# LoRA stage in the scan's block: twelve tiles prepared beside the last scan batch, the last rows kept on chip

**Profiler page.** The page is one execution under the profiler, slowest core; times in us unless marked ns, Lnnn a source line. Parts: engine busy times, 40 slices in busy tenths (PEclk is TensorE's granted clock), DMA queues, the critical chain, the costliest instruction groups (busy, mean ns, idle before and its releaser), DMA issues. The chain is left out here.

```text
span 1782.0 us, 21465 instructions
## 1 busy us (share of the span) xinstructions
PE 1642.1 (92%) x6226; PEld 1100.4 (62%) x6226; DVE 1469.1 (82%) x2166; ACT 987.1 (55%) x2090; POOL 896.2 (50%) x685
## 2 busy tenths in 40 slices
PE   8999999999998789999999999999999999674896
PEld 3445444444545578777777777787687777442742
DVE  4778887778886489999999899999899998993545
ACT  3234333333443378787786786886786886551300
POOL 1111211111131377777787777777777777872111
PEclk9999999999999999999999999999999999998898
DMA  8000000100010220300202102103003003002101
GB/s 321 24 13 31 23 19 18 36 19 18 22 29 16 75 97 1 119 1 21 111 1 96 37 1 96 36 1 129 4 1 131 1 1 119 1 1 103 65 30 65
DMA packets 40004, 85.95 MB, mean 48 GB/s; under 512 B 8336, under 2 KB 9616, under 8 KB 39888
## 3 DMA queue, kind: packets, MB, share of 16 engines
q1 hardware_dynamic: 39888, 84.60, 13.7%
HBM read 71.75 MB, written 12.85 MB: 47 GB/s over the span
## 5 line engine op out<-in xcount | busy, mean ns | idle before, releaser
L1305 POOL TENSOR_TENSOR c_state<-c_dtx,c_B_all 128x1024 f32<-128x1024 f32 x256 | 599.3, 2356 | 86.5 <-PE c_y L1569 75.8
L1509 DVE TENSOR_TENSOR_SCAN c_decay<-c_decay,c_state 128x1024 f32<-128x1024 f32 x256 | 586.5, 2291 | 46.7 <-ACT c_decay L1377 32.5
L1569 PE MATMUL c_y<-c_state,c_ident 128*128 128x256 f32 x2048 | 491.5, 384 | 35.1 <-DVE c_state L1511 33.4
L1377 ACT ACTIVATE c_decay<-c_dt,c_A_neg 128x256 f32<-128x256 f32 x1024 | 425.1, 463 | 148.0 <-DVE c_state L1511 132.3
L1569 PEld LDWEIGHTS c_y<-c_state,c_ident 128*128 128x128 f32 x2048 | 387.2, 192 | 120.1 <-DVE c_state L1511 39.5
L1511 DVE TENSOR_TENSOR c_state<-c_decay,c_C_all 128x1024 f32<-128x1024 f32 x256 | 313.4, 1224 | 8.8
L1601 PE MATMUL c_front<-c_xnT,c_in_proj 128*128 128x256 f32 x992 | 238.1, 387 | 9.8 <-ACT c_xc L1439 9.8
L1601 PEld LDWEIGHTS c_front<-c_xnT,c_in_proj 128*128 128x128 f32 x992 | 185.4, 191 | 50.8 <-issue 15.0
L822 PE MATMUL a_down_bank<-a_w_down,a_actT 128*128 128x512 f32 x352 | 162.7, 612 | 4.3 <-ACT a_actT L709 4.3
L320 POOL TENSOR_TENSOR a_rstd<-a_var_eps,a_minus_half 128x3 f32<-128x3 f32 x22 | 18.8, 854 | 272.5 <-DVEq L548 223.1
L779 PE MATMUL a_mm<-a_w_up,a_xnT 128*128 128x512 f32 (+1 forms) x384 | 155.1, 554 | 0.0
(11 more groups left out here) (254 smaller groups left out, 1838.4 us busy)
## 6 DMA issues: line engine op xcount, KB each, us to landing
c_B_all<-bc_rows SPq DMA_DIRECT2D x32, 512.0 KB, 6.9
c_C_all<-bc_rows SPq DMA_DIRECT2D x32, 512.0 KB, 7.7
a_x_in<-x SPq DMA_DIRECT2D x16, 256.0 KB, 2.7
c_in_proj<-in_proj SPq DMA_DIRECT2D x2, 2048.0 KB, 15.2
a_x_res<-x SPq DMA_DIRECT2D x16, 256.0 KB, 2.7
x_after_router<-a_x_out SPq DMA_DIRECT2D x16, 256.0 KB, 2.1
c_x_in<-x_after_router SPq DMA_DIRECT2D x8, 512.0 KB, 4.0
c_x_res<-x_after_router SPq DMA_DIRECT2D x8, 512.0 KB, 3.7
```

What stands on the lines that cost most here:

```text
L1305: X.tensor_tensor(state[:, g, :].rearrange("p (n l) -> p n l", n=GN), a, B_all[:, parity, g * GN:(g + 1) * GN, :], ALU.mult).then_inc(inpu ...
L1377: last = A.activation(decay[g % 2][:, n, :], dt[:, j % 2, :], ACT.Exp, scale=A_neg[:, j, g * GN + n:g * GN + n + 1])
L1509: V.tensor_tensor_scan(hidden, hidden, state[:, g, :], 0.0, ALU.mult, ALU.add).then_inc(scanned, 1)
L1569: last = T_.matmul(y_bank[j % 2][:, 0:L], ident[:], state[:, g, n * L:(n + 1) * L], start=(g == 0 and n == 0), stop=(g == G - 1 and n == G ...
```

**Old kernel.**

- median of 3 runs: 1785.92 us (1783.07 to 1790.91)
- profiled execution, own time: 1784.1 us
- span of that execution in the trace: 1782.0 us
- granted TensorE clock, mean: 0.98
- PE busy: 1642.1 us (92%)
- DVE busy: 1469.1 us (82%)
- ACT busy: 987.1 us (55%)
- POOL busy: 896.2 us (50%)

**Computes.**

```python
# third: selective scan, per batch of 256 rows
proj = h @ in_proj_w;  x, z = split(proj)
xc = silu(conv4(x));  dt, B, C = projections of xc, normalised
for t: state = exp(dt_t * A) * state + dt_t * B_t * x_t;  y_t = sum_n(state * C_t)
f = ((y + D * xc) * silu(z)) @ out_proj_w

# fourth: gated LoRA, over all 2048 rows
h = relu(layernorm(xf @ gw1.T + gb1) * ln_gamma + ln_beta)
gates = h @ gw2.T + gb2                      # 8 experts, best 2, softmax of the two
counts = how many rows chose each expert     # an expert over its capacity gives nothing
f = xf @ weight.T + sum_e w_e * (xf @ lora_A[e]) @ lora_B[e] / 16
```

**Change tried.** Both stages now issue into one block, and each engine's LoRA tasks are part of the scan's slot plan.

- Each batch of the scan takes the row statistics of its result itself: VectorE after the residual add (slots 11 and 30), with a small ScalarE copy into a table.
- The rows of the last two batches (four tiles) are added straight into the LoRA stage's `x_all` and are neither stored nor loaded.
- In the last scan batch the other twelve tiles are loaded, normalised (on ScalarE, no longer on VectorE), turned, moved and projected, one tile in every two slots, through one PSUM bank.
- After the last batch only four tiles are left to prepare. The remaining weights are loaded after the last row statistics.

```diff
@@ selective_scan
-        8: [("x_first", 1)], 9: [("dt", 4), ("x", 1), ("y", 1), ("out_apply", 0)],
-        10: [("conv_first", 1)], 11: [("conv", 1)], 12: [("x_first", 2)],
+        8: [("x_first", 1)], 11: [("conv", 1), ("out_stat", 0)], 9: [("dt", 4), ("x", 1), ("y", 1), ("out_apply", 0)],
+        10: [("conv_first", 1)], 12: [("x_first", 2)],
...
-        30: [("z_first", 3), ("z", 3), ("out_store", 0)], 
+        30: [("z_first", 3), ("z", 3), ("out_store", 0), ("out_stat", 1)], 
...
+    ROWS = 2 * (BATCHES - 2)
+    PLAN[0] += [("rows_load", 0), ("rows_stats", 0)]
+    PLAN[1] += [("rows_shift", 0)]
+    for t in range(ROWS):
+        PLAN[2 * t + 4] += [("rows_norm", t)]
+        PLAN[2 * t + 5] += [("rows_turn", t)]
+        PLAN[2 * t + 6] += [("rows_side", t)]
...
-    BEHIND = {"act": {"turn": 1, "x": 1, "z": 1, "conv": 1, "ssm": 2, "ssm_mean": 2, "dt": 1},
+    BEHIND = {"act": {"turn": 1, "x": 1, "z": 1, "conv": 1, "ssm": 2, "ssm_mean": 2, "dt": 1,
+                      "rows_turn": 1, "rows_side": 1},
...
+    def rows_out(b, k):
+        return stage.x_all[:, b * TC + k, :] if isinstance(b, int) and b >= BATCHES - 2 else x_res[:, k, :]
...
         def out_store(t, n):
             b, _ = t
+            if isinstance(b, int) and b >= BATCHES - 2:
+                return
...
-            rows = shaped(k, x_res[:, k, :])
-            X.tensor_tensor(rows, normed(k), rows, ALU.add).then_inc(x_ready, 1)
+            X.tensor_tensor(shaped(k, rows_out(b, k)), normed(k), shaped(k, x_res[:, k, :]), ALU.add).then_inc(x_ready, 1)
...
+        def out_stat(t, k):          # ScalarE
+            act.wait_ge(rows_stat_ready, b * TC + k + 1)
+            A.copy(stage.rows_mean_var(b * TC + k), rows_stat).then_inc(rows_stat_moved, 1)
...
+        def out_stat(t, k):          # VectorE
+            dve.wait_ge(x_ready, b * TC + k + 1)
+            after(V.bn_stats(stat6[:], rows_out(b, k)))
+            wait(dve, rows_stat_moved, b * TC + k)
+            after(V.bn_aggr(rows_stat, stat6[:]))
+            dve.sem_inc(rows_stat_ready, 1)
@@ gated_lora
+    BESIDE = TILES - 4
+    PARTS = ((0, BESIDE), (BESIDE, BESIDE + 2), (BESIDE + 2, BESIDE + 3), (BESIDE + 3, TILES))
...
+        def normalise(t):            # ScalarE
+            wait(act, turned, t - 1)
+            act.wait_ge(shift_ready, 1 + sum(t >= first for first, _ in PARTS[1:]))
+            A.activation(xn[:, t % 2, :], x_all[:, t, :], ACT.Identity, bias=shift[:, t:t + 1], scale=rstd[:, t:t + 1])\
+                .then_inc(xn_ready, 1)
...
+        def turn(t):                 # TensorE
+            pe.wait_ge(xn_ready, t + 1)
+            if t < BESIDE:
+                bank = out_bank[0]
+                wait(pe, side_moved, t)
+            else:
+                bank = turn_bank[t % 2]
                 wait(pe, xnT_ready, t - 1)
...
+        def rest():                  # TensorE
+            pe.wait_ge(*before.weighed)
+            turn(BESIDE)
+            for t in range(BESIDE, TILES):
                 if t + 1 < TILES:
                     turn(t + 1)
                 side(t)
...
+            pe.wait_ge(*before.done)
             for t in range(3):
                 main(t)
```

More of the change, by code:

```diff
@@ L928, in load, with selective_scan @@
                 .then_inc(loaded, 16)
-def selective_scan(nc, ctx, io, before, projection, x_in_dram, x_out_dram):
+def selective_scan(nc, ctx, space, io, before, projection, x_in_dram, x_out_dram):
     BATCHES, L, H = x_in_dram.shape
@@ L1038, in selective_scan @@
     stat6 = sb("stat6", [P, 6])
-    mean_var = sb("mean_var", [P, TC, 2])
-    rstd = sb("rstd", [P, TC])
-    shift = sb("shift", [P, TC])
     out_stats = sb("out_stats", [P, 8])
+    in_stats = sb("in_stats", [P, 16])
+    mean_var = in_stats[:, 0:4].rearrange("p (k s) -> p k s", k=TC)
+    rstd, shift = (in_stats[:, c:c + TC] for c in (6, 8))
+    ln_eps, rows_stat = in_stats[:, 10:12], in_stats[:, 12:14]
     norm_w, rms_eps = rows_w[:, 0:1], rows_w[:, 1:2]
@@ L1045, in selective_scan @@
     out_rstd, out_shift = out_stats[:, 3:4], out_stats[:, 4:5]
[L1046 to L1049, removed]
+    front_bank = space.enter_context(nc.psum_tensor("c_front", [P, 512], F32))
+    back_bank = space.enter_context(nc.psum_tensor("c_back", [P, 512], F32))
+    y_bank = [space.enter_context(nc.psum_tensor(f"c_y{j}", [P, 512], F32)) for j in range(2)]
+    decay = [space.enter_context(nc.psum_tensor(f"c_decay{j}", [P, GN, L], F32)) for j in range(2)]
     out_proj_in, small_in, A_in = sem("out_proj_in"), sem("small_in"), sem("A_in")
@@ L1091, in selective_scan @@
     ALL = range(SLOTS)
+    class Stage:
+        pass
+    stage = Stage()
     class Batches:
@@ L1114, in one @@
                         continue
-                    if name.startswith("out") or (name == "y" and n < 0):
+                    if name.startswith("rows"):
+                        batch, there = now, itself and isinstance(now[0], int) and now[0] == BATCHES - 1
+                    elif name.startswith("out") or (name == "y" and n < 0):
                         batch, there = before, previous
@@ L1253, in out @@
                 src = of(x_in_b, b)
-                wait(sp, stored, b * 16)
+                if isinstance(b, int) and b == BATCHES - 1:
+                    sp.wait_ge(x_ready, b * TC)
+                else:
+                    wait(sp, stored, b * 16)
+                    sp.sem_inc(pace, 1)
+                    wait(sp, rows_stat_ready, b * TC)
                 sp.sem_inc(pace, 1)
@@ L1550, in out @@
             dve.sem_inc(stats_out, 1)
+        def out_stat(t, k):
+            b, _ = t
+            dve.wait_ge(x_ready, b * TC + k + 1)
+            dve.sem_inc(pace, 1)
+            after(V.bn_stats(stat6[:], rows_out(b, k)))
+            wait(dve, rows_stat_moved, b * TC + k)
+            dve.sem_inc(pace, 1)
+            after(V.bn_aggr(rows_stat, stat6[:]))
+            dve.sem_inc(rows_stat_ready, 1)
         return Batches("dve", dve, main, {
+            "out_stat": out_stat,
             "norm": norm, "ssm_apply": ssm_apply,
@@ L1683, in tensor, with gated_lora @@
             "out_part": lambda t, n: out(t, n // 4, n % 4), "out": lambda t, k: out(t, k, 3)})
-    class Stage:
-        pass
-    stage = Stage()
+    stage.ident, stage.mean_var = ident, rows_mean_var
+    stage.rows_mean_var = lambda t: rows_mean_var[:, t, :] if isinstance(t, int) else \
+        rows_mean_var[:, bass.ds(t, 1), :].rearrange("p o n -> p (o n)")
+    stage.projected = (front_done, BATCHES * NF)
+    stage.weighed_but_last = (weighed, (BATCHES - 1) * DC * G)
+    stage.gated_but_last = (y_ready, (BATCHES - 1) * DC)
+    stage.weighed = (weighed, BATCHES * DC * G)
+    stage.summed = (summed, BATCHES * DC * G)
+    stage.rows_stored = (stored, 16 * (BATCHES - 2))
+    stage.rows_stat_moved = rows_stat_moved
+    stage.done = (rows_stat_moved, BATCHES * TC)
     stage.sync, stage.gpsimd, stage.vector, stage.scalar, stage.tensor = sync, gpsimd, vector, scalar, tensor
     return stage
-def gated_lora(nc, io, x_in_dram, x_out_dram):
+def gated_lora(nc, ctx, io, before, x_in_dram, x_out_dram):
     tokens, H = x_in_dram.shape
@@ L1714, in gated_lora @@
     assert TILES % 2 == 0 and TILES * E * 2 <= 512
[L1716 to L1806, removed]
-                    sp.dma_start(side_w[:, :, cols], io[name].rearrange("(c p) o -> p c o", p=P)).then_inc(side_in, 16)
-            for j in range(LOADS):
-                if j == 1:
-                    load_side_weights()
-                sp.dma_start(x_all[:, j * step:(j + 1) * step, :], x_in_t[:, j * step:(j + 1) * step, :])\
-                    .then_inc(x_loaded[j], 16)
@@ new lines, in sb, with bank, sem, turned_tiles @@
+    def sb(name, shape, dt=F32):
+        return ctx.enter_context(nc.sbuf_tensor("d_" + name, shape, dt))
+    def bank(name):
+        return ctx.enter_context(nc.psum_tensor("d_" + name, [P, 512], F32))
+    def sem(name):
+        return ctx.enter_context(nc.semaphore("d_" + name))
+    def turned_tiles(name):
+        return sb(name, [P, TILES // 2, HC, P])
+    x_all = sb("x_all", [P, TILES, H])
+    xnT_first = turned_tiles("xnT_first")
+    hid = sb("hid", [P, TILES, HID])
+    hid2 = sb("hid2", [P, TILES, HID])
@@ new lines, in gated_lora @@
+    out_normed = sb("out_normed", [P, OUT])
+    xn = sb("xn", [P, 2, H])
+    lora_B = sb("lora_B", [ER, OUT])
+    hidT = sb("hidT", [HID, TILES, P])
+    ffn_w = sb("ffn_w", [P, HC, OUT])
+    sb("apart", [P, 2560])
+    xnT_second = turned_tiles("xnT_second")
+    sb("apart2", [P, 4096])
+    side_all = sb("side_all", [P, TILES, SIDE])
+    side_w = sb("side_w", [P, HC, SIDE])
+    minus_half = sb("minus_half", [P, TILES])
+    var_eps = sb("var_eps", [P, TILES])
+    rstd = sb("rstd", [P, TILES])
@@ new lines, in gated_lora @@
+    shift = sb("shift", [P, TILES])
+    sb("apart3", [P, 1024])
+    gw2 = sb("gw2", [HID, E])
+    rows = {name: sb(name, [P, n]) for name, n in
```

(293 more changed lines are left out.)

143 lines of the change are left out of this document (40 added, 103 removed).

**Predicted.** It took TensorE as full in earlier batches (70.00 of 70 us) and VectorE as pacing the last (39.29 of 40). Sum: 1785.9 - 33 + 4 + 3 + 4 = 1764 us, range 1754 to 1776.

**Effect.** Faster: a run takes 0.7% less time than it did.

| | before | after |
|---|---|---|
| median | 1786.64 us (6 runs) | 1774.69 us (1772.09 to 1776.69, 6 runs) |
| ratio | | 0.993, 95% interval 0.9918 to 0.9943 |
| profiled execution, own time | 1784.1 us | 1772.09 us |
| span in the trace | 1782.0 us | 1770.4 us |

A forecast was written before the change was run, and what follows sets the result against it.

The forecast's parts named there:

- The serial stretch: Last residual add to first main matmul: no trip through DRAM, four tiles left, 46.5 us becomes about 13, a gain of 33.
- The tiles beside the last batch: Last scan batch: twelve tiles fit on ScalarE on average, but decays come late where four softplus steps meet them; 4 us charged.
- The row statistics: Statistics on VectorE in the scan: 4 us over six earlier batches; batch 6's, paid in full in the last batch, with shift 3.
- most of the statistics hide: Batches before the last: TensorE full (70.00 of 70), VectorE has 5.9 us free per 70; 4 us over six batches.
- The 3 us for the last batch: Last scan batch: VectorE pays in full for the statistics of batch 6, with the shift about 3 us.
- The shift of the twelve tiles: VectorE in the last scan batch: counted together with the statistics of batch 6, about 3 us for both.
- The second pass stays as it is: LoRA stage from the first main matmul to the end: claimed unchanged, with no term in the sum.
- +11 for the scan: Scan: charges of 4 us for the tiles, 3 for the last batch's statistics with shift, 4 for statistics over six batches.
- The way to slower that it named: Last batch: one bank, four TensorE-ScalarE handovers a tile; 3 us per tile adds 36 instead of 4, 1796 us; slower 0.03.

**Why the time came out at 1774.7 and not at 1764.**

**The main cause.** The change takes 32.8 us out of the serial stretch between the last residual add of the scan and the first main matmul of the LoRA stage (46.5 to 13.7 us). It lengthens the scan by 16.7 us, mainly since the row statistics now stand on VectorE, which paces the scan, and wait there for GpSimd. With the second statistics of a batch one slot later, where the add has ended, the kernel took 1763.5 us and the scan was 6.3 shorter; with statistics over 16 columns of 512 it took 1764.9, the scan 6.0 shorter; with both 1759.2, the scan 9.5 shorter.

**The serial stretch: right.** The prediction took 33 us off this stretch, since about 13 would be left for the last statistics and four tiles; 13.7 were measured. Half of the gain is the twelve tiles: with them prepared after the scan this stretch took 29.7 us and the kernel 1789.2, no faster than before (ratio 1.0). The other 16.8 us, the trip through DRAM and the statistics in series, were gained in that run too, and the longer scan (1012.1 us instead of 994.0) ate them.

**The tiles beside the last batch: charged with 4 us, cost 0.0.** The prediction feared that ScalarE's decays come late where softplus and a tile meet in one slot. From slot 4 to slot 30 the last batch took 96.54 us with the tiles and 96.54 without them.

**The row statistics: the step that failed.** The prediction charged 4 us for the six batches between the first and the last (1 to 6 of 0 to 7), "most of the statistics hide", from TensorE being full and VectorE having 5.9 us free in 70. These six took 765.6 us instead of 752.4: 13.2 us, not 4. The 3 us for the last batch were right in size, 119.3 instead of 116.3. Two things were missed. First, an operation put on an in-order engine brings its wait with it: in slot 30 VectorE stood 3.29 us for an add that GpSimd makes behind an input product and a gate; six such waits make 19.7 us. Second, idle time of VectorE in the busy share is not free for any step at any place: of 36.4 us of new work and waiting, 19.2 were absorbed by idle time that had stood before the scans, and about half was paid. Taken away alone, wait and work were each worth about 6 us of the scan, and 9.5 together.

**The shift of the twelve tiles: underrated within the 3 us.** Next to two statistics it had about a microsecond there. VectorE, which makes this small step at the start of the last batch, waited 0.82 us for GpSimd's power (variances to the power of -1/2) and then took 2.18 us for 128 x 12 elements. Two slots later the same step took 0.56 us, and the first four slots of the last batch 15.8 us instead of 18.0.

**"The second pass stays as it is": 2.5 us off.** From the first main matmul on it takes 103.2 us instead of 100.7, and the stretch of the scan's last output projection 1.7 us longer than before; both were put at nothing. Windows of the trace give the granted clock as a share of full speed (the number after the five engines' busy times; start and end come first). Before, the last sums with the output projection, then the gates and the next main tile:

```profile
1614.62:1630.30 15.68, 15.68 (x40) 7.52 (x40) 1.36 (x3) 1.66 (x5) 1.99 (x2) 1.00 0.05 19
...
1694.73:1703.80 9.07, 9.07 (x41) 6.03 (x42) 4.25 (x16) 0.22 (x1) 0.00 (x0) 0.81 0.01 2
```

After, the same two:

```profile
1631.62:1649.00 17.38, 17.38 (x40) 8.40 (x40) 2.24 (x5) 1.85 (x6) 1.99 (x2) 0.90 0.00 0
...
1680.59:1691.28 10.69, 10.69 (x41) 6.94 (x42) 4.25 (x16) 0.22 (x1) 0.00 (x0) 0.68 0.00 0
```

The same instructions ran at 0.90 and 0.68 of the full clock instead of 1.00 and 0.81, 1.7 and 1.6 us longer; TensorE has two levels, 1.2 and 2.4 GHz, and the windows under 1.00 mix them. Ahead of the first window TensorE had waited 2.74 us for the last sums (1.47 in the kernel before), but this wait is not shown to be the reason: with statistics over 16 columns it was 1.34 us, and the same stretch took 17.5 us at 0.90. Ahead of the second it had prepared four tiles, not sixteen. With all sixteen prepared after the scan the second window was back at 0.81 and 9.0 us and the whole second pass at 100.7; in the kernel after and the four runs with four tiles there it took 102.3 to 103.3.

**The sum.** +0.3 + 16.7 + 1.7 - 32.8 + 2.5 = -11.6 us in the traces. The forecast was +11 for the scan and -33. Its range, 1754 to 1776, holds 1774.7 near the upper end, and in part by luck: the 4 us charged to the tiles, which cost nothing, cover part of the 9.2 that were missing for the statistics of batches 1 to 6. The way to slower that it named, 3 us for each tile in the last batch, did not occur. Not settled: from slot 30 of batch 6 to slot 4 of the last batch the scan falls 4.1 us further behind the kernel before, 2.2 of them by the shift; how the rest divides between the statistics of slot 30 and the other new steps there stays open.

**What to carry to other kernels.**

A step moved into a pipelined loop costs its time plus the wait that it brings to an in-order engine; find in the timeline when its input is really ready, and put it behind that: one slot was worth 6 us of the scan here. Idle time in the busy share of the pacing engine is not room for any step; charge new work and its wait on that engine in full first, then take off only the idle time that rows show in the slots just behind it, here about half. Work on engines with real slack, as the tiles on ScalarE and TensorE in a stretch that VectorE paces, can be free: 96.54 us with them and without.

**What the runs showed of the hardware.**

VectorE's shift, the small step that turns means and scales of rows into the bias of their normalise, reads two tensors in SBUF. It took 0.16 us in the tail (128 x 1 and 128 x 2), where GpSimd was idle. On 128 x 12 it took 2.18 us from 1517.37 to 1519.55 beside a product of GpSimd that ran from 1517.18 to 1519.52, and 0.56 us from 1525.08 to 1525.64 beside an add that ran from 1524.88 to 1525.61: both times it ended when GpSimd's instruction did. The waiting stands in the trace as busy time of the small step, not as idle time before it. The Trainium skill, in "SBUF — State Buffer", section "SBUF: two separate sides", says that such an operation and one of GpSimd that reads SBUF share a pair of ports, and that whichever starts first keeps it for its whole instruction; this trace agrees, with 2.18 us behind a product that had started 0.19 us earlier.

GpSimd's power, an elementwise step, grew with its columns: 0.56 us for 128 x 1, 0.70 for 128 x 2, 2.27 for 128 x 12 and 2.91 for 128 x 16. TensorE's clock after the shorter preparation was lower in the gates than before (0.68 against 0.81), although the 10.54 us of main matmuls between ran at 1.00 in both, the full 2.4 GHz.
